# A mixture-of-experts tail on one core: four gathers ahead in place of eight, and the expert number read at another place

## The chip, the cores and the metric

The kernel runs on one core of a Trainium2 chip. The metric is the device time of one launch in microseconds; less is better. The input is a batch of 8 images of 64 channels and 16 by 16 pixels, 2048 pixels or tokens in all.

## The reference, cut to what matters

Four residual stages follow each other: a deformable convolution, a recurrent scan over the 256 pixels of each image, a second deformable convolution, and a mixture of eight experts of which each token uses two. The change touches the last stage alone:

```python
logits = flat @ router_w.T                       # flat: 2048 tokens x 64
probs = jax.nn.softmax(logits, axis=-1)
topk_probs, topk_idx = jax.lax.top_k(probs, 2)
topk_probs = topk_probs / (jnp.sum(topk_probs, axis=-1, keepdims=True) + 1e-09)
h1 = jnp.einsum('nc,ehc->neh', flat, w1)         # 8 experts, 64 -> 682
h3 = jnp.einsum('nc,ehc->neh', flat, w3)
h = jax.nn.silu(h1) * h3
y = jnp.einsum('neh,ech->nec', h, w2)            # 682 -> 64
out = jnp.einsum('ne,nec->nc', gates, y)
```

## The kernel before, in words

The stages run one after the other. In the last one the 4096 pairs of token and expert are sorted by expert into NT = 39 tiles of 128 rows, each of one expert. The normalised tokens lie in a table in device memory, `xrows`, 256 bytes a row (a high and a low half in 16 bits each).

GpSimd (POOL) moves the rows. `fetch(t)` (L1156 to L1162) gathers the 128 rows of tile t by their indices into slot t of `xg`, which has room for every tile, and raises the semaphore `m_g{t % AHEAD}`. `spread(t)` (L1164 to L1168) waits until the result of tile t is in `ybuf` (`m_ys`) and scatters it to `yrows`. GpSimd issues AHEAD gathers first, and then, for each t, `fetch(t + AHEAD)` and `spread(t)`. What GpSimd issues goes in that order: a gather that stands behind a scatter is issued after the scatter. From AHEAD on a gather also waits until TensorE has used tile t - AHEAD (`m_xtp`).

TensorE's order is written out by hand. In turn t of its loop (L746 to L754) it does:

- `first(t)`: 8 matmuls of 341 columns in two groups of four (m = 0 into `duo0`, m = 1 into `duo1`), the hidden layer of tile t. Between the groups it calls `expert(t + 1)`, a read of tile t + 1's expert number from the table `etab` into a register of TensorE's sequencer (L685: a load and two register instructions).
- `turn_tokens(t + 1)` (L692): waits for the gather of tile t + 1 and transposes its rows.
- `turn_hidden(t - 1)` (L720): six transposes of the gated hidden layer of tile t - 1.
- `second(t - 2)` (L733): twelve matmuls of 128 columns, the output of tile t - 2.

ScalarE copies the transposed tokens (L1050), computes Silu of the first half (L1058) and casts the transposed hidden layer (L1067, twice a tile). VectorE gates (L1615), forms the low half of the hidden layer (L1624, twice a tile), and last adds up the two column groups of the output, `rows_out(t - 2)` (L1630), which releases `spread(t - 2)`. In turn t VectorE does these for tiles t, t - 1 and t - 2, in that order. After the last scatter has landed, the rows are read back, weighted, summed, transposed and stored.

Of the kernel before, what the change touches and what calls it, by code (L numbers as in the profile page):

```python
# [84 lines left out]
NT = (2 * B * T + E * (TILE - 1)) // TILE  # L85
NP40 = NT + 1
DUMP = 5120
AHEAD = 8
BIG = 2.0 ** 100
RND = 1.5 * 2.0 ** 23  # L90

# [1 line left out]
def build(nc, x, consts, conv_w, conv_b, sample_w, bn, lstm_u, lstm_v, lstm_b, router, w13, w2, out):  # L93
    with ExitStack() as ctx:
# [132 lines left out]
        def s(name):  # L227
            if name not in S:
                S[name] = sem(name)
            return S[name]  # L230
# [10 lines left out]
        for n in ("ld_const", "ld_mean", "ld_x", "ld_conv", "ld_lstm", "ld_w", "ld_late",  # L241
# [9 lines left out]
                  "m_y", "m_ys", "m_rows", "m_yld", "m_gate", "m_mix", "m_sum", "m_tr",  # L251
                  *[f"m_g{k}" for k in range(AHEAD)],
                  "m_out", "st_out"):
# [128 lines left out]
        def _(pe):  # L382
# [243 lines left out]
            for n in range(STEPS):  # L626
                r, t = n // W, n % W
# [55 lines left out]
            def expert(t):  # L683

                return pe.value_load(etab[0:1, t:t + 1], min_val=0, max_val=E - 1)  # L685

            def turn_tokens(t):

                pe.wait_ge(s(f"m_g{t % AHEAD}"), 16 * (t // AHEAD + 1))
                if t > 0:  # L690
                    pe.wait_ge(s("m_xts"), t)
                nc.tensor.transpose(bank[4][:, 0:64].bitcast(F16), xg[:, t, :], ident16[:, :])\  # L692
                    .then_inc(s("m_xtp"), 1)

            def first(t):

                e = owners[t]

                n = HID // 2
                pe.wait_ge(s("m_xts"), t + 1)  # L700
                for m in range(2):
                    if t > 0:
                        pe.wait_ge(s(("m_silu", "m_hid")[m]), t)
                    for half in range(2):
                        for part in range(2):
                            at = 2 * SLOT + part * EW + m * HID + half * n
                            mm = nc.tensor.matmul(duo[m][:, half * 512:half * 512 + n], xts[:, t % 3, :],  # L707
                                                  w16[:, bass.ds(e * SLOT + at, n)],
                                                  start=(part == 0), stop=(part == 1))
                    mm.then_inc(s("m_h"), 1)  # L710
                    if m == 0 and t + 1 < NT:
                        owners.append(expert(t + 1))

            def turn_hidden(t):

                pe.wait_ge(s("m_hid"), t + 1)
                for b in range(EB):
                    if t > 0 and b % 4 == 0:
                        pe.wait_ge(s("m_hl"), 2 * t - 1 + b // 4)
                    mm = nc.tensor.transpose(bank[6 + b // 4][:, b % 4 * 128:b % 4 * 128 + 128],  # L720
                                             htok[:, t % 2, b * 128:b * 128 + 128], ident[:, :])
                    if b in (3, EB - 1):
                        mm.then_inc(s("m_ht"), 1)

            def second(t, e):

                if t > 0:
                    pe.wait_ge(s("m_ys"), t)
                for b in range(EB):
                    if b % 4 == 0:  # L730
                        pe.wait_ge(s("m_hl"), 2 * t + 1 + b // 4)
                    for part in (hh, hl):
                        mm = nc.tensor.matmul(bank[5][:, 0:2 * C],  # L733
                                              part[:, t % 3, b * 128:b * 128 + 128],
                                              w216[:, bass.ds(e * HP + (2 * HP + b * 128), 128)],
                                              start=(b == 0 and part is hh), stop=(b == EB - 1 and part is hl),
                                              skip_group_check=True)
                mm.then_inc(s("m_y"), 1)
# [5 lines left out]
            owners = [expert(0)]  # L744
            turn_tokens(0)
            for t in range(NT + 2):  # L746
                if t < NT:
                    first(t)
                    if t + 1 < NT:
                        turn_tokens(t + 1)  # L750
                if 1 <= t <= NT:
                    turn_hidden(t - 1)
                if t >= 2:
                    second(t - 2, owners[t - 2])  # L754
# [325 lines left out]
        def _(gp):  # L1080
# [75 lines left out]
            def fetch(t):  # L1156

                if t >= AHEAD:
                    gp.wait_ge(s("m_xtp"), t - AHEAD + 1)
                gp.indirect_dma_start(xg[:, t, :], None, xrows[:, :],  # L1160
                                      bass.IndirectOffsetOnAxis(ap=xidx[:, t:t + 1], axis=0))\
                    .then_inc(s(f"m_g{t % AHEAD}"), 16)  # L1162

# [5 lines left out]

            for t in range(AHEAD):  # L1170
                fetch(t)
# [563 lines left out]
```

## Time and profile before

| | us |
|---|---|
| median of 3 runs | 848.35 |
| lowest and highest of them | 847.96 and 851.75 |
| the profiled execution | 851.75 |
| its span, first to last instruction | 849.0 |

The profiled execution is the slowest of the three; 2.75 us of it lie outside its span. In the rows below, PE is TensorE's matmul row and PEld its weight load, DVE is VectorE, ACT is ScalarE, POOL is GpSimd. An instruction with x4 behind it is four in a row, merged. The ends of matmuls are modelled, and matmuls overlap, so distances between starts say more than durations. Brackets at the end of a row give the idle time of that engine before it and what ended it.

### The profile page before, as it was taken

Reading aid. Unit: us, or ns where it says so; the run is one execution under the profiler, and the core shown is the slowest. Engines: PE = TensorE matmul, PEld = TensorE weight load, DVE = VectorE, ACT = ScalarE, POOL = GpSimd, SP = SyncE. Lnnn points to the kernel's source line nnn. Section 1 sums busy time; section 2 is a strip of 40 time slices with the busy share of each in tenths; the row PEclk is TensorE's granted clock in tenths of the full one; section 3 lists DMA queues with packets and bytes.
Section 4 is the critical chain, followed back from the end, with each engine's and each line's share of the span. In section 5 each row is a group of like instructions: output and inputs, shape, how many; then the busy total and the mean of one; then the engine's idle time right before and its main releaser. Section 6 shows DMA issues by size and latency. Waiting matters only on the chain.

```text
span 849.0 us, 16095 instructions
## 1 busy us (share of the span) xinstructions
PE 671.9 (79%) x5341; PEld 529.2 (62%) x5341; DVE 503.5 (59%) x1661; ACT 422.4 (50%) x1477; POOL 237.2 (28%) x209
## 2 busy tenths in 40 slices
PE   5799998767777766777888899768999845999992
PEld 3378796555566555556656666556889733777771
DVE  4588884456554655664334434446988566777773
ACT  3477674233333555553344444455677522666660
POOL 0677672000000000000022000007787014666641
PEclk9899998555555555555555555557999956999996
DMA  9900000000000000000000000000000000111102
GB/s 217 221 2 2 2 2 1 2 1 0 2 1 1 2 0 2 1 1 1 1 1 1 1 2 0 2 1 1 2 2 2 2 25 15 23 24 23 23 17 79
DMA packets 12769, 14.97 MB, mean 18 GB/s; under 512 B 5873, under 2 KB 8626, under 8 KB 12690
## 3 DMA queue, kind: packets, MB, share of 16 engines
q1 hardware_dynamic: 9906, 11.26, 5.7%
q0 software_dynamic: 2496, 2.56, 1.4%
q8 instruction: 45, 0.74, 0.4%
q14 instruction: 34, 0.28, 0.1%
q10 hardware_dynamic: 288, 0.13, 0.1%
HBM read 11.62 MB, written 2.33 MB: 16 GB/s over the span
## 4 chain that ended last, share of the span: by engine, by line
PE 57%; DVE 17%; ACT 12%; issue 10%; DMA 2%; DVEq 1%; POOL 0%; SPq 0%; POOLq 0%; ACTq 0%
PE duo L707 6%; DVE bank L1475 6%; PE duo L632 5%; PE bank L632 5%; PE bank L474 5%; PE duo L422 5%; DVE hr L1479 4%; ACT duo L1005 4%; ACT bank L1009 4%; PE bank L457 4%; PE duo L634 3%; PE bank L634 3%; PE bank L720 3%; PE bank L733 3%; PE duo L457 2%
## 5 line engine op out<-in xcount | busy, mean ns | idle before, releaser
L1106 POOL TENSOR_TENSOR st<-tent,tentx 128x768 f32<-128x768 f32 x72 | 112.0, 1584 | 174.2 <-DVE tentx L1249 126.3
L1475 DVE TENSOR_TENSOR_SCAN bank<-duo,scan_add 64x24 f32<-64x24 f32 x256 | 52.8, 206 | 126.7 <-ACT duo L1005 126.3
L1106 POOL TENSOR_TENSOR st<-sq 128x768 f32<-128x768 f32 x9 | 13.5, 1527 | 307.9 <-DVE sq L1464 307.9
L636 PE MATMUL bank<-hr,lv 64*64 64x8 f32 x512 | 91.6, 251 | 0.0
L632 PE MATMUL bank<-hr,lv 64*64 64x8 f32 x256 | 48.6, 261 | 51.9 <-DVE hr L1479 51.8
L632 PEld LDWEIGHTS bank<-hr,lv 64*64 64x64 f32 x256 | 36.5, 202 | 81.6 <-DVE hr L1479 81.6
L632 PE MATMUL duo<-hr,lv 64*64 64x8 f32 x256 | 48.6, 261 | 46.7 <-DVE hr L1479 46.4
L636 PEld LDWEIGHTS bank<-hr,lv 64*64 64x64 f32 x512 | 84.4, 223 | 0.0
L632 PEld LDWEIGHTS duo<-hr,lv 64*64 64x64 f32 x256 | 36.5, 202 | 76.5 <-DVE hr L1479 76.3
L1479 DVE SCALAR_TENSOR_TENSOR hr<-tog,bank 64x8 f32<-64x8 f32 x256 | 39.6, 155 | 73.5 <-ACT bank L1009 73.5
L474 PE MATMUL bank<-zw,shi 128*128 128x128 f16 x576 | 78.9, 219 | 0.8 <-ACT osb L851 0.5
L474 PE MATMUL bank<-zw,hid 128*128 128x128 f16 x576 | 78.9, 219 | 0.0
L1257 DVE SCALAR_TENSOR_TENSOR hid<-bank,shi 128x512 f16<-128x512 f32 x96 | 64.8, 686 | 16.8 <-ACT shi L841 16.2
L841 ACT ACTIVATE shi<-bank 128x512 f16<-128x512 f32 x96 | 57.2, 596 | 28.2 <-PE bank L457 27.4
L1005 ACT ACTIVATE duo<-duo 64x16 f32<-64x16 f32 x128 | 19.6, 153 | 102.4 <-PE duo L634 102.3
L707 PE MATMUL duo<-w13s,st 128*128 x312 | 59.9, 315 | 9.8 <-issue 8.9
L1005 ACT ACTIVATE duo<-bank 64x16 f32<-64x16 f32 x128 | 19.6, 153 | 93.9 <-PE bank L634 93.6
L457 PE MATMUL bank<-ident,st 128*128 128x128 f32 x384 | 59.6, 279 | 2.3 <-DVE hid L1257 2.1
L474 PEld LDWEIGHTS bank<-zw,shi 128*128 128x128 f16 x576 | 56.3, 98 | 1.8 <-DVE hid L1257 1.5
L474 PEld LDWEIGHTS bank<-zw,hid 128*128 128x128 f16 x576 | 56.3, 98 | 1.5
L1615 DVE SCALAR_TENSOR_TENSOR hid<-duo,wsc,st 128x682 f32<-128x682 f32 x39 | 36.2, 928 | 29.0 <-ACT st L1058 23.4
L1009 ACT ACTIVATE bank<-bank 64x8 f32<-64x8 f32 x256 | 37.6, 147 | 29.8 <-DVE bank L1475 2.2
(240 smaller groups left out, 1586.0 us busy)
## 6 DMA issues: line engine op xcount, KB each, us to landing
w13s<-w SPq DMA_DIRECT2D x16, 320.0 KB
w2s<-w SPq DMA_DIRECT2D x4, 320.0 KB
st<-yrows SPq DMA_DIRECT2D x2, 512.0 KB, 4.4
st<-xrows,xidx POOLq DMA_INDIRECT x39, 2.5
yrows<-st,yidx POOLq DMA_INDIRECT x39, 2.2
samw<-sample_w SPq DMA_DIRECT2D x2, 288.0 KB, 4.1
xs<-x SPq DMA_DIRECT2D x2, 256.0 KB, 4.6
xrows<-st SPq DMA_DIRECT2D x1, 512.0 KB, 2.6
```

The costliest lines, as they stand in the source:

```text
L457: mm = nc.tensor.transpose(bank[3 + g % RING][:, k * 128:k * 128 + 128], st[m % 2][:, t, tap, half * 128:half * 128 + 128], ident[:, :])
L474: mm = nc.tensor.matmul(bank[6][:, lo:lo + 2 * C], part[:, place(p, h), k, :], zw[p][:, half, tap, :, :].rearrange("p k c -> p (k c)"), st ...
L632: nc.tensor.matmul(both[:, 0, t, :], lv[:, C:2 * C], prev, start=False, stop=True, skip_group_check=True)
L636: nc.tensor.matmul(go, lv[:, 2 * C:3 * C], prev, start=False, stop=True, skip_group_check=True).then_inc(s("l_o"), 1)
L707: mm = nc.tensor.matmul(duo[m][:, half * 512:half * 512 + n], xts[:, t % 3, :], w16[:, bass.ds(e * SLOT + at, n)], start=(part == 0), stop ...
L841: nc.scalar.activation(shi[:, place(m % 2, g), :, :].rearrange("p k n -> p (k n)"), bank[3 + g % RING][:, :], ACT.Copy, scale=SSCALE / (1 ...
L1005: nc.scalar.activation(gate_in[:, 1:3, :], both, ACT.Tanh).then_inc(s("l_act"), 1)
L1009: nc.scalar.activation(tcell[:, :], cell[:, :, 2], ACT.Tanh, scale=0.5).then_inc(s("l_tc"), 1)
L1106: nc.gpsimd.tensor_tensor(st[p][:, t, k:k + KG, :].rearrange("p k (y x) -> p k y x", x=16), ty, tx, ALU.mult)\
L1257: nc.vector.scalar_tensor_tensor(out=slo[:, place(m % 2, g), :, :].rearrange("p k n -> p (k n)"), in0=bank[3 + g % RING][:, :], scalar=SSC ...
L1475: nc.vector.tensor_tensor_scan(cell[:, :, :].rearrange("p b k -> p (b k)"), gates, scan_add[:, :, :].rearrange("p b k -> p (b k)"), 0.0, A ...
L1479: nc.vector.scalar_tensor_tensor(out=hr[:, n % (2 * W), :], in0=tog[:, :], scalar=1.0, in1=tcell[:, :], op0=ALU.add, op1=ALU.mult).then_in ...
```

## The change

AHEAD goes from 8 to 4. `first` gets the expert number as an argument, and the read of the next one stands in the loop behind `first`, ahead of `turn_tokens(t + 1)`, and no longer between the two groups of four matmuls.

```diff
-AHEAD = 8
+AHEAD = 4
...
-            def first(t):
-
-                e = owners[t]
+            def first(t, e):
...
                     mm.then_inc(s("m_h"), 1)
-                    if m == 0 and t + 1 < NT:
-                        owners.append(expert(t + 1))
...
                 if t < NT:
-                    first(t)
+                    first(t, owners[t])
                     if t + 1 < NT:
+                        owners.append(expert(t + 1))
                         turn_tokens(t + 1)
```

Lines behind the edit move up by up to three in the changed file (L707 becomes L705, L720 becomes L716, L733 becomes L729, L1160 becomes L1157, L1167 becomes L1164).

GpSimd's queue at the start of the last stage, before. `DMA st0<-xrows,xidx` is a gather, `DMA yrows<-st1,yidx` a scatter (`xg` and `ybuf` are views of the tiles `st0` and `st1`).

```order
98 L1160 DMA st0<-xrows,xidx 128x128 [waits m_idx,m_xrow]
99 L1160 DMA st0<-xrows,xidx 128x128 x7
100 L1160 DMA st0<-xrows,xidx 128x128 [waits m_xtp,m_idx]
101 L1167 DMA yrows<-st1,yidx 9216x64 [waits m_ys]
102 L1160 DMA st0<-xrows,xidx 128x128 [waits m_xtp]
```

The same place now:

```order
98 L1157 DMA st0<-xrows,xidx 128x128 [waits m_idx,m_xrow]
99 L1157 DMA st0<-xrows,xidx 128x128 x3
100 L1157 DMA st0<-xrows,xidx 128x128 [waits m_xtp,m_idx]
101 L1164 DMA yrows<-st1,yidx 9216x64 [waits m_ys]
102 L1157 DMA st0<-xrows,xidx 128x128 [waits m_xtp]
```

Nine gathers (tiles 0 to 8) stood ahead of the first scatter, and now five (tiles 0 to 4). The gather behind the scatter of tile k was that of tile k + 9, and is now that of tile k + 5.

TensorE's queue in the middle of the loop, turn 4, before (TENSOR_LOAD is the read of the expert number, ISA a register instruction):

```order
2796 L707 MATMUL duo0<-w13s,st1 128x341
2797 L685 TENSOR_LOAD etab
2798 L685 ISA x2
2799 L707 ISA [waits m_hid]
2800 L707 MATMUL duo1<-w13s,st1 128x341
2801 L707 ISA
2802 L707 MATMUL duo1<-w13s,st1 128x341
2803 L707 ISA
2804 L707 MATMUL duo1<-w13s,st1 128x341
2805 L707 ISA
2806 L707 MATMUL duo1<-w13s,st1 128x341
2807 L692 MATMUL bank4<-ident16,st0 128x128 [waits m_xts,m_g5]
```

The same place now:

```order
2796 L705 MATMUL duo0<-w13s,st1 128x341
2797 L705 ISA [waits m_hid]
2798 L705 MATMUL duo1<-w13s,st1 128x341
2799 L705 ISA
2800 L705 MATMUL duo1<-w13s,st1 128x341
2801 L705 ISA
2802 L705 MATMUL duo1<-w13s,st1 128x341
2803 L705 ISA
2804 L705 MATMUL duo1<-w13s,st1 128x341
2805 L685 TENSOR_LOAD etab
2806 L685 ISA x2
2807 L692 MATMUL bank4<-ident16,st0 128x128 [waits m_xts,m_g1]
```

The read moved from ahead of the second group of four to behind it, next to the transpose that waits for the gather. Nothing else changes its place, and the number of instructions on each engine stays as it was.

## Rows read from the trace of the kernel before

**Rows 1.** The page: busy time by engine, and the granted clock in 40 slices.

```profile
PE 671.9 (79%) x5341; PEld 529.2 (62%) x5341; DVE 503.5 (59%) x1661; ACT 422.4 (50%) x1477; POOL 237.2 (28%) x209
PEclk9899998555555555555555555557999956999996
```

**Rows 2.** Busy time by stretch: start:end, length, engines, clock, DMA share, GB/s.

```profile
714.80:834.30 119.50, 106.13 (x1043) 82.76 (x1040) 82.82 (x156) 74.86 (x153) 70.79 (x73) 1.00 0.10 22
590.00:680.00 90.00, 85.06 (x969) 75.82 (x969) 70.87 (x117) 61.75 (x143) 55.42 (x40) 1.00 0.01 2
680.00:714.80 34.80, 13.39 (x80) 10.42 (x81) 24.32 (x79) 6.15 (x10) 7.68 (x8) 0.51 0.06 19
```

**Rows 3.** The token transposes of the loop, L692, and TensorE's waits there.

```profile
L692 PE MATMUL bank<-ident,st x34: 216/219/220, 724.5 to 823.3; 128*128 128x128 f16 x34
...
PE duo L707 <- issue: 7.8, 33, 0.3
...
PE bank L692 <- DMA st<-xrows,xidx: 4.7, 1, 4.7
```

**Rows 4.** Timeline of all engines, one turn of the loop, start, us, engine, work.

```profile
784.38 0.22 PE L692 MATMUL bank<-ident,st 128*128 128x128 f16 x1
784.49 0.85 PE L720 MATMUL bank<-ident,hid 128*128 128x128 f32 x6
785.17 0.83 PE L733 MATMUL bank<-w2s,zw 128*128 x12
785.21 0.86 ACT L1067 CAST zw<-bank 128x512 f16<-128x512 f32 x2 [0.31 <-PE bank L720]
785.83 1.02 DVE L1624 TENSOR_TENSOR zw<-bank,zw 128x512 f16<-128x512 f32 x2 [0.26 <-ACT zw L1067]
785.84 0.74 PE L707 MATMUL duo<-w13s,st 128*128 x4
786.76 0.76 PE L707 MATMUL duo<-w13s,st 128*128 x4 [0.18 <-issue]
786.76 0.28 DVE L1630 TENSOR_REDUCE st<-bank 128x64 f32<-128x128 f32 x1
787.33 0.98 POOL L1167 DMA_INDIRECT yrows<-st,yidx  x1 [0.79 <-DVE st L1630]
787.35 0.22 PE L692 MATMUL bank<-ident,st 128*128 128x128 f16 x1
788.62 0.97 POOL L1160 DMA_INDIRECT st<-xrows,xidx  x1 [0.30 <-issue]
```

**Rows 5.** The same timeline where the loop starts: TensorE and POOL.

```profile
711.30 2.51 PE L707 MATMUL duo<-w13s,st 128*128 x8 [0.46 <-ACT st L1050]
...
721.52 0.22 PE L692 MATMUL bank<-ident,st 128*128 128x128 f16 x1
...
722.66 0.97 POOL L1160 DMA_INDIRECT st<-xrows,xidx  x1 [0.30 <-issue]
...
724.36 0.99 POOL L1167 DMA_INDIRECT yrows<-st,yidx  x1 [0.72 <-DVE st L1630]
...
725.66 0.96 POOL L1160 DMA_INDIRECT st<-xrows,xidx  x1 [0.30 <-issue]
```

**Rows 6.** TensorE where the loop ends, tile 38, with no read behind it.

```profile
823.29 0.22 PE L692 MATMUL bank<-ident,st 128*128 128x128 f16 x1
...
824.73 1.33 PE L707 MATMUL duo<-w13s,st 128*128 x8
825.89 0.82 PE L720 MATMUL bank<-ident,hid 128*128 128x128 f32 x6
```

**Rows 7.** From issue to landing, L1160: the loop's 30 gathers.

```profile
L1160 POOL DMA_INDIRECT st<-xrows,xidx x30: 965/969/974, 722.7 to 809.6; - x30
...
DMA to landing us min/median/max: 2.4/2.5/3.6
```

**Rows 8.** DMA view, 1.2 us from a gather's issue (728.72) on.

```profile
q8 instruction: 1, 0.02, 7.2%
...
st<-xrows,xidx POOLq DMA_INDIRECT x1, 3.4
```

**Rows 9.** DMA view, 1.3 us around another gather's issue (785.57).

```profile
st<-xrows,xidx POOLq DMA_INDIRECT x1, 2.5
```

## The prediction

> **What bounds the kernel now.** I read the page first: TensorE is busy for 79% of the span, more than any other engine, and its clock is at the low level in the middle slices, the recurrent scan, which the change leaves alone [rows 1]. The change lies in the last stage, so the next view is the busy time by stretch. Between 714.8 and 834.3 us TensorE is busy 106 of 119.5 us, at a granted clock of 1.00, that is 2.4 GHz [rows 2]. The third view is the list of that loop's token transposes (L692), one per tile: 34 of them, tiles 5 to 38, start between 724.5 and 823.3 us, and none of them waits. The only transpose of the stage that waited for a gather is that of tile 0 (4.7 us) [rows 3]. With the starts from the timeline, 721.52 for tile 4 and 823.29 for tile 38, a tile takes (823.29 - 721.52) / 34 = 2.99 us [rows 5, 6]. The fourth view is the timeline of one turn [rows 4]: TensorE goes from one group to the next without a wait for another engine. The one hole is 0.18 to 0.3 us ahead of the second group of L707, with "issue" as its cause [rows 3, 4]. So the loop is bound by TensorE's own queue, the read of the expert number in it. The gathers run far ahead: the one issued at 788.62, behind the scatter of tile 22, is that of tile 31, which is not wanted before nearly five tiles later.
>
> **The price of the read before.** From the first matmul of group m = 0 (785.84) to the transpose at 787.35 are 1.51 us [rows 4]. In the turn of tile 38, which has no read, the same eight matmuls take 825.89 - 824.73 = 1.16 us [rows 6]; what follows there is L720, since there is no further tile. So the read costs 0.35 us of TensorE's time per tile, and TensorE alone needs 2.99 - 0.35 = 2.64 us.
>
> **Part one, AHEAD 8 to 4.** No instruction is added. What changes is which scatter a gather stands behind on GpSimd. Before, the gather of tile k + 9 stood behind the scatter of tile k; now it is the gather of tile k + 5. The scatter waits for L1630, which adds up tile k in turn k + 2, after the casts (L1067) and the subtractions (L1624) of tile k + 1. So I follow the chain from a token transpose, in the rows of one turn [rows 4]:
>
> - transpose at 784.38 (tile 25), casts at 785.21, L1624 at 785.83, L1630 at 786.76, scatter of tile 22 at 787.33: 2.95 us;
> - the gather behind it is issued at 788.62: 1.29 us more. Sum 4.24 us.
> - Where the loop begins the same chain is 721.52 (tile 4) to 724.36 (scatter of tile 1) to 725.66: 4.14 us [rows 5]. The other turns lie between these two, and I take 4.18.
> - From issue to landing the loop's 30 gathers took 2.4 to 3.6 us with a median of 2.5 [rows 7]. They are of two kinds: about one in four takes 3.0 or more, as the one issued at 728.72, beside a packet of the instruction queue, with 3.4 [rows 8]; the others are near the one at 785.57 with 2.5 [rows 9]. Three parts 2.5 and one part 3.4 give 2.72.
> - From landing to transpose: tile 0's gather landed shortly before its transpose, and I take 0.06.
>
> Sum: 4.18 + 2.72 + 0.06 = 6.96 us from the transpose of tile k + 3 to that of tile k + 5, two tiles later. TensorE now takes 2 x 2.99 = 5.98 us for two tiles, so the chain wins, by 0.98 us for two tiles, and a tile takes 3.48 us. Each transpose then waits some 0.85 us for its gather (3.48 - 2.64).
>
> It begins at once. The gather of tile 5 takes the place that tile 9's had, issued at 722.66; with 2.78 us it is ready at 725.44, and tile 5's transpose would want it at about 721.52 + 2.99 = 724.51. That of tile 6 is issued at 725.66 and ready at 728.44 [rows 5]. Tiles 5, 7, 9, ... and 6, 8, 10, ... are two chains side by side. Tile 38 is the last of the even one, 16 pairs behind tile 6: 728.44 + 16 x 6.96 = 839.80. Before it was 823.29 [rows 6]. The difference is **16.5 us**. What comes after tile 38's transpose is as before, since no gather is left, and neither turn has a read.
>
> The ends of this term: with 2.5 us for every gather the pair takes 6.74 us and tile 6 is ready at 728.22, so 836.06 and +12.8. With one gather in two at 3.4 (2.95) it is 7.19 and 728.67, so 843.71 and +20.4. That is far for a median of 2.5; one in three (2.8) gives 7.04, 728.52 and +17.9. I take the middle.
>
> The Trainium skill, DMA: Bandwidth & Descriptors, section "Anatomy of one DMA — SWDGE (gpsimd) path", states a fit for a DMA issued by GpSimd: 2.0 us plus its bytes over 436 thousand per us. A gather moves 128 rows of 256 bytes, 32.8 KB, so an estimate by that page is 2.08 us. The trace does not agree: its shortest in the loop is 2.4 [rows 7].
>
> **Part two, the read behind the second group.** The same 38 reads are made, each with its two register instructions, and the queue is passed by four matmuls. The nearest row for its price at the new place is the price at the old one, 0.35 us. The other end is nothing: if the transpose behind it waits for a gather anyway, the read runs in that wait, and 0.85 us of wait cover 0.35. I take nothing, as the chain of part one holds no step of TensorE ahead of its transpose. A gain by the read alone is excluded as long as the chain binds; the second group is done 0.35 us earlier, VectorE's gating (L1615) too, but the casts and L1624 still wait for transposes behind the gather. If the cover were gone the read would cost what it did, so again no change. At the loop's start the clock is low, eight matmuls take 2.51 us in place of 1.33 and show no hole [rows 5, 6], so nothing is to be had there either.
>
> **Sum.** Against the profiled execution: 851.75 + 16.5 = 868.2. It is the slowest of three runs; against the median, 848.35 + 16.5 = **864.9 us**.
>
> **The rivals.**
>
> 1. The chain from transpose to scatter shrinks when TensorE has to wait, as nothing else is queued on the other engines; then nothing is lost, 848 to 850 us. It would have to fall from 4.18 to 5.98 - 2.78 = 3.20 us, by 0.98. Against it: in the turn shown, the casts waited for TensorE (0.31 us idle), L1624 for the casts (0.26), the scatter for L1630 (0.79) [rows 4]; each follows its predecessor and not a queue, so little can shrink.
> 2. The other side, faster: the gathers come in time and the read, now next to a short transpose, hides behind matmuls that are still queued. Then every turn is worth 2.64 us: 34 x 0.35 = 11.9 us less, 836.5 us. It decides if a pair's chain falls under 5.3 us, which is 1.7 less than the rows say, and for the read there is no sign of cover: four queued matmuls did not cover it before [rows 4].
> 3. The clock falls to 1.2 GHz because TensorE idles in every turn. For it: in the stretch before the loop, where TensorE was busy 13 of 35 us, the granted clock is 0.51. Against it: the loop and the second convolution have 1.00 throughout [rows 2], and the idle time of 0.85 us a turn comes between groups of 2.64; no stretch here has that pattern. If it came, a tile would cost twice 2.64: 34 x (5.28 - 2.99) = +78, 926 us; a part of the loop at that level, so much less.
> 4. A gather lands much sooner, now that fewer are ahead of it, say in 2.1 us, below every row of the loop. The pair takes 4.18 + 2.1 + 0.06 = 6.34 us, tile 6 is ready at 727.82, tile 38 at 829.26: +6.0, 854.3 us. But in the loop they were issued three us apart already, so no gather was held up by another. By the figure of the page named above it would come out so.
>
> **How the numbers follow.** Forecast 0.85, rivals 0.04, 0.03, 0.04 and 0.04. A measurement of this kernel can tell about 0.5% (4.2 us) from no change. Forecast, rival 3 and rival 4 are all slower by more: 0.93. Within: 0.04. Faster: 0.03. The range holds the forecast alone, 0.85: from 847.96 + 11.5 = 859.5 (the low end of the landing time, and 1.3 us for what the faster gating may give at the start) to 851.75 + 17.9 = 869.7. I give 859.5 to 869.7.
>
> **What would show it.** In the profile after: token transposes with an idle time of 0.6 to 1.5 us ahead of them, ended by the gather, from tile 5 on; a mean distance of 3.4 to 3.55 us between them; no hole ahead of the second group of L705; from transpose to gather 4.1 to 4.3 us; clock 1.00 from about 715 to 850; GpSimd's gather 2.5 to 2.7 us ahead of the transpose that uses it. The prediction is wrong if transposes don't wait (rivals 1 and 2), if groups of L705 take 1.3 us each (rival 3), or if the landing is under 2.3 us (rival 4).

## The result, and the profile after

| | before | after |
|---|---|---|
| median, us | 848.15 (4 runs) | 868.75 (4 runs) |
| lowest to highest | 847.67 to 851.75 | 866.28 to 869.38 |
| the profiled execution | 851.75 | 870.4 |
| its span | 849.0 | 868.5 |

The changed kernel takes 1.0233 times as long, with a 95% interval of 1.0208 to 1.0259 (this ratio is taken over more runs than the table's four). The medians of the table are 20.6 us apart, where 16.5 were forecast. The time lies in the range given. The page after, the lines that answer to [rows 1]:

```profile
PE 672.0 (77%) x5341; PEld 528.9 (61%) x5341; DVE 508.4 (59%) x1661; ACT 422.1 (49%) x1477; POOL 237.2 (27%) x209
...
PEclk8899997555555555555555555569999659999996
```

TensorE is busy for the same 672 us in a longer span, so the 20 us are waits. The list of waits from 705 us on names them (who waited, for whom, us in total, times, longest):

```profile
PEld bank L692 <- DMA st<-xrows,xidx: 40.3, 30, 4.8
...
PE bank L692 <- DMA st<-xrows,xidx: 29.2, 25, 4.7
...
POOL st L1157 <- issue: 8.8, 29, 0.3
```

Before, only tile 0's transpose waited for a gather [rows 3]. Now the list has 25 of 39, for 29.2 us in all, by the rows of the matmuls. Tile 0's 4.7 us are among them, and six of the others are holes of 0.15 to 0.28 us, no longer than the read's; waits of 0.8 us or more stand ahead of 18 of the 34 transposes from tile 5 on, 23.3 us in all. The timeline shows two turns in a row, and what the forecast had wrong in them:

```profile
780.82 0.23 PE L692 MATMUL bank<-ident,st 128*128 128x128 f16 x1 [1.28 <-DMA st<-xrows,xidx]
...
781.64 0.86 ACT L1064 CAST zw<-bank 128x512 f16<-128x512 f32 x2 [0.29 <-PE bank L716]
...
782.25 1.02 DVE L1621 TENSOR_TENSOR zw<-bank,zw 128x512 f16<-128x512 f32 x2 [1.47 <-ACT zw L1064]
782.27 1.33 PE L705 MATMUL duo<-w13s,st 128*128 x8
...
783.19 0.28 DVE L1627 TENSOR_REDUCE st<-bank 128x64 f32<-128x128 f32 x1
...
783.75 0.99 POOL L1164 DMA_INDIRECT yrows<-st,yidx  x1 [1.80 <-DVE st L1627]
783.78 0.22 PE L692 MATMUL bank<-ident,st 128*128 128x128 f16 x1 [0.18 <-issue]
...
785.04 0.97 POOL L1157 DMA_INDIRECT st<-xrows,xidx  x1 [0.30 <-issue]
...
787.48 0.10 PEld L692 LDWEIGHTS bank<-ident,st 128*128 128x128 f16 x1 [1.25 <-DMA st<-xrows,xidx]
787.48 0.23 PE L692 MATMUL bank<-ident,st 128*128 128x128 f16 x1 [0.90 <-DMA st<-xrows,xidx]
```

The chain is there as forecast, step for step as in [rows 4]: transpose 780.82, casts 781.64, L1621 782.25, L1627 783.19, scatter 783.75 (2.93 us), gather 785.04 (1.29 more), and the transpose two tiles later at 787.48, 2.44 us behind the issue. Sum 6.66 us, with a quick gather. But the two turns are not alike. The first takes 2.96 us and ends with a transpose whose gather had already landed: its hole of 0.18 us is "issue", the read. Only the second, of 3.70 us, waits for its gather.

Not every gather was that quick. The line's view gives, for the 31 gathers issued between 720 and 830 us, the time from issue to landing (min, median, max):

```profile
L1157 POOL DMA_INDIRECT st<-xrows,xidx x31: 968/968/973, 720.7 to 828.1; - x31
...
DMA to landing us min/median/max: 2.3/2.5/4.2
```

The one that took 4.2 us was issued at 812.87, and a window of 3.8 us behind its issue has a packet of the instruction queue in it, as the slow gather of [rows 8] had:

```profile
q8 instruction: 1, 0.02, 2.3%
```

Late gathers are in both traces; before, nobody waited for them. That the packet makes them late is not shown: of the nine late ones of tiles 5 to 38 here, five have such a packet between issue and landing and four have none, and before, the gather issued at 740.67 had one and landed after 2.5 us. From tile 4's transpose (719.40) to tile 38's (842.80) are 123.4 us, before 101.8: 21.6 us more for 34 tiles, 3.63 us a tile and not 3.48. (The loop began 2.1 us earlier in this execution, which is why the span grew by 19.5.)

### The profile page after: what moved, and what is told of

Its sections match the earlier page's. It is cut to its first block, busy times and chain, and to the rows that moved or that the text cites. A ratio compares the mean times of both kernels' runs of the same rounds, so it can differ in the third digit from the quotient of the medians.

```text
span 868.5 us, 16095 instructions
## 1 busy us (share of the span) xinstructions
PE 672.0 (77%) x5341; PEld 528.9 (61%) x5341; DVE 508.4 (59%) x1661; ACT 422.1 (49%) x1477; POOL 237.2 (27%) x209
## 3 DMA queue, kind: packets, MB, share of 16 engines
q0 software_dynamic: 2496, 2.56, 1.4%
## 4 chain that ended last, share of the span: by engine, by line
PE 47%; DVE 20%; ACT 11%; issue 10%; DMA 7%; POOL 2%; DVEq 1%; SPq 1%; POOLq 0%; ACTq 0%
DMA st<-xrows,xidx 6%; DVE bank L1472 6%; PE duo L632 5%; PE bank L632 5%; PE bank L474 4%; DVE hr L1476 4%; PE duo L422 4%; ACT duo L1002 4%; ACT bank L1006 4%; PE duo L634 3%; PE bank L634 3%; PE bank L457 3%; PE duo L705 3%; DVE hid L1254 2%; PE duo L598 2%
## 5 line engine op out<-in xcount | busy, mean ns | idle before, releaser
L1621 DVE TENSOR_TENSOR zw<-bank,zw 128x512 f16<-128x512 f32 x78 | 39.9, 553 | 34.9 <-ACT zw L1064 34.9
L705 PE MATMUL duo<-w13s,st 128*128 x312 | 55.1, 322 | 0.9 <-ACT st L1047 0.9
L1164 POOL DMA_INDIRECT yrows<-st,yidx x39 | 38.4, 985 | 58.9 <-DVE st L1627 58.9
```

## The experiments

Two theories at the start. A: the gathers' chain through GpSimd's queue is the whole loss. B: the read's new place, next to the wait for the gather, gives the 4 us above the forecast. Each ratio below is to the kernel before, run beside it on the same chip (medians from 850.1 to 851.7 us there).

**Each half alone.** The kernel before with AHEAD 4, the read in its old place:

```diff
-AHEAD = 8
+AHEAD = 4
```

> Half of the change alone: AHEAD 4, the read of the expert number stays between the two groups of four matmuls. Theory A (the gathers' chain through GpSimd costs all of it, the place of the read nothing): 867 to 870 us, the token transposes wait for their gathers as in the changed kernel, mean distance of tiles 3.55 to 3.65 us. Theory B (of the 20.6 us lost, the 4 above the forecast come from the read, which now stands next to the wait for the gather): 863.5 to 866 us.

Measured 870.55 us, ratio 1.0232 (1.0204 to 1.0260), the same as the whole change. Then the read alone, AHEAD 8:

```diff
...
-                    if m == 0 and t + 1 < NT:
-                        owners.append(expert(t + 1))
...
                     if t + 1 < NT:
+                        owners.append(expert(t + 1))
                         turn_tokens(t + 1)
```

> The other half alone: AHEAD 8, the read behind the second group. Theory A: 847 to 849.5 us, no transpose but tile 0's waits for a gather, and the hole of the read stands in the token transpose's place, about 0.3 us a tile. Theory B: 851 to 853 us.

Measured 848.78 us, ratio 0.9994 (0.9980 to 1.0008). The waits of its loop:

```profile
PEld bank L692 <- issue: 18.5, 36, 0.6
...
PE bank L692 <- issue: 5.2, 23, 0.3
```

The hole went from L707 [rows 3] to the transpose; where it shows, it kept its size (7.8 us in 33 holes before, 5.2 in 23 here), and a tile takes 3.00 us. A holds, B falls: the number of gathers ahead makes the loss, the place of the read nothing.

**Slots or place in the queue?** One more gather ahead, in the changed kernel:

```diff
-AHEAD = 4
+AHEAD = 5
```

> The changed kernel with AHEAD 5: the gather behind the scatter of tile k is that of tile k + 6, wanted three turns and not two after the transpose that starts the chain. Theory A: the chain of 4.2 + 2.5 to 3.9 us has three turns of 2.99 = 8.97 us, so nothing waits: 847.5 to 850 us. A rival (each gather less in flight costs its share, 20.6 us over four steps): about 863 us.

Measured 849.25 us, ratio 0.9987 (0.9977 to 0.9997). And four slots, with each scatter issued one turn of the loop later:

```diff
                 if t + AHEAD < NT:
                     fetch(t + AHEAD)
-                spread(t)
+                if t > 0:
+                    spread(t - 1)
+            spread(NT - 1)
```

> The changed kernel with AHEAD 4 kept, but each scatter issued one turn of GpSimd's loop later, so that the gather of tile k + 5 stands behind the scatter of tile k - 1 and the rule that a gather waits for its slot's transpose is the same. Theory A (the place behind the scatter is what costs, not the number of slots): 847.5 to 850.5 us. Rival (four slots are too few, the wait for a transpose holds the gather): 866 us or more.

Measured 849.34 us, ratio 0.9990 (0.9974 to 1.0006). In both no transpose of the loop waits for a gather: the list has the read's holes ahead of the transposes' matmuls and nothing else, here for five ahead; with the later scatter they are the same 5.3 us, 23 times.

```profile
PE bank L692 <- issue: 5.3, 23, 0.4
```

The gathers of the loop still took up to 3.9 us. So it isn't the number of gathers in flight, nor the wait for a slot's transpose: a gather that stands one scatter earlier is in time. Five ahead are as good as eight.

**The law, one step further.** Three ahead, in the changed kernel:

```diff
-AHEAD = 4
+AHEAD = 3
```

> The changed kernel with AHEAD 3: the gather behind the scatter of tile k is that of tile k + 4, wanted one turn after the transpose that starts the chain, so that the whole chain stands in every turn. Theory A at clock 1.00: 4.2 + 2.7 = 6.9 to 7.0 us a tile, 35 tiles, 868.8 - 21 + 35 x 4.0 = 988 us; if the granted clock is at the low level in much of the loop, the transposes in the chain are slower and a tile takes up to 7.6 us, 1010 us. A rival that the cost grows evenly with each gather less: 890 us.

Measured 994.83 us, ratio 1.1715 (1.1672 to 1.1758). The chain stands in every turn. From the timeline, three transposes, and the loop's window (us, busy times, clock):

```profile
799.91 0.29 PE L692 MATMUL bank<-ident,st 128*128 128x128 f16 x1 [3.12 <-DMA st<-xrows,xidx]
...
802.59 2.49 PE L705 MATMUL duo<-w13s,st 128*128 x8
807.55 0.23 PE L692 MATMUL bank<-ident,st 128*128 128x128 f16 x1 [2.47 <-DMA st<-xrows,xidx]
...
809.00 1.33 PE L705 MATMUL duo<-w13s,st 128*128 x8
814.24 0.29 PE L692 MATMUL bank<-ident,st 128*128 128x128 f16 x1 [3.91 <-DMA st<-xrows,xidx]
```

```profile
727.00:966.00 239.00, 143.31 (x894) 104.89 (x892) 73.75 (x133) 65.03 (x133) 65.60 (x68) 0.72 0.04 10
```

The turns take 7.64 and 6.69 us, and 7.18 on the mean from tile 4 to tile 38. With waits of 2.0 to 3.9 us in each, the granted clock goes to and fro between its two levels, 0.72 on the mean, and the eight matmuls take 2.49 us in one turn and 1.33 in the next.

**Is the read covered by the wait?** The changed kernel, with one read for all tiles. It leaves out the 38 reads of the loop, and every tile uses the weights of tile 0's expert, so only its time is of use:

```diff
-                        owners.append(expert(t + 1))
+                        owners.append(owners[0])
```

> The changed kernel (AHEAD 4) with the 38 reads of the loop left out: every tile uses the register that was read for tile 0, so the experts' weights are those of tile 0's expert and part of the computation is changed. The forecast's own claim (each transpose waits 0.85 us and covers the read): same as the changed kernel, 868 to 870 us. Theory C (after a late gather the next turn starts with its gather already there, there the read is not covered, and a turn's least time is 2.96 us and not 2.64): 1 to 3 us less, 865.5 to 868 us, and shortest distances between transposes of 2.6 to 2.7 us.

Measured 866.02 us, ratio 1.0196 (1.0167 to 1.0225) against 1.0233. The intervals overlap, so the total doesn't settle it. From tile 4's transpose to tile 38's are 120.7 us, against 123.4, but these are single executions with their own late gathers: four ahead with the read in its old place had 121.8. What does tell is the length of the short turns:

```profile
728.56 0.23 PE L692 MATMUL bank<-ident,st 128*128 128x128 f16 x1 [1.39 <-DMA st<-xrows,xidx]
...
731.18 0.22 PE L692 MATMUL bank<-ident,st 128*128 128x128 f16 x1
```

2.62 us in place of 2.96. So the read was not covered where a gather was in time; how much of the total that is stays open. With AHEAD 8 the same edit gives the price of the reads by themselves:

```diff
-AHEAD = 4
+AHEAD = 8
...
-                        owners.append(expert(t + 1))
+                        owners.append(owners[0])
```

> The same with AHEAD 8: the price of the reads by themselves, with no gather in the way (the experts' weights are those of tile 0's expert, so part of the computation is changed). By the forecast's rows 0.35 us a tile: 38 x 0.35 = 13 us, less a few turns at the low clock, so 835.5 to 839 us. A rival (another engine is close behind TensorE, so little is won): 844 us or more.

Measured 833.53 us, ratio 0.9814 (0.9778 to 0.9850), 2.55 us a tile in place of 2.99. GpSimd, one turn:

```profile
782.19 0.99 POOL L1164 DMA_INDIRECT yrows<-st,yidx  x1 [0.30 <-issue]
...
783.48 0.97 POOL L1157 DMA_INDIRECT st<-xrows,xidx  x1 [0.30 <-issue]
...
784.75 0.99 POOL L1164 DMA_INDIRECT yrows<-st,yidx  x1 [0.31 <-issue]
```

It waits for nobody: 784.75 - 782.19 = 2.56 us is the turn of its own queue. So the reads cost at least 0.44 us a tile, more than the 0.35 that I had read from the loop's end, and the next bound is GpSimd. (Here too every tile uses tile 0's expert.)

**A place where the read is free?** The read behind the hidden layer's transposes, AHEAD 8:

```diff
-AHEAD = 4
+AHEAD = 8
...
                     if t + 1 < NT:
-                        owners.append(expert(t + 1))
                         turn_tokens(t + 1)
                 if 1 <= t <= NT:
                     turn_hidden(t - 1)
+                if t + 1 < NT:
+                    owners.append(expert(t + 1))
```

> AHEAD 8, and the read behind the six transposes of the hidden layer, where TensorE's sequencer has the longest lead over the array: at that place in the trace of before its next register instruction starts 0.56 us ahead of the matmul that it belongs to, against 0.42 us at the old place. Theory: the hole shrinks by 0.1 to 0.25 us a tile, 840 to 846 us. Rival (the read costs the same at any place): 848 to 850 us.

Measured 850.47 us, ratio 1.0006 (0.9988 to 1.0025). My theory fell. The timeline of TensorE shows no hole at all by its own reckoning, and the turn is as long as ever:

```profile
781.83 0.22 PE L692 MATMUL bank<-ident,st 128*128 128x128 f16 x1
781.88 0.83 PE L716 MATMUL bank<-ident,hid 128*128 128x128 f32 x6
782.83 0.90 PE L729 MATMUL bank<-w2s,zw 128*128 x12
783.69 1.34 PE L705 MATMUL duo<-w13s,st 128*128 x8
784.86 0.22 PE L692 MATMUL bank<-ident,st 128*128 128x128 f16 x1
```

L729 starts 0.95 us behind L716's first, where it was 0.68 [rows 4], and L705 0.86 behind L729, where it was 0.67. TensorE's sequencer handles an instruction before the array gets to it (in the turn of [rows 4] L733's first register instruction starts 0.56 us ahead of L733's first matmul); this is its lead. What the read takes from it seems to be missing further on. That made a new theory, D: the loop is bound by the sequencer, and the way to win is to take instructions out of its queue. The same read behind the second group, AHEAD 8, without the check of its bounds:

```diff
-                return pe.value_load(etab[0:1, t:t + 1], min_val=0, max_val=E - 1)
+                return nc.values_load(etab[0:1, t:t + 1], engines=(mybir.EngineType.PE,), min_val=0, max_val=E - 1,
+                                      skip_runtime_bounds_check_because="etab is min(a count, E - 1)")
```

> AHEAD 8, the read behind the second group, without its two register instructions that check the number's bounds (the table is already limited to 0 to 7). In the trace of the changed kernel the read takes TensorE's sequencer 0.65 us from the load to the next instruction, 0.29 of it from the first of the two on. Theory D (the loop is bound by the sequencer's instructions, so what leaves its queue leaves the tile): 0.25 to 0.4 us a tile less until another queue binds, 835.5 to 840 us. Theory E (only the load's own latency counts, the checks lie under it): 847.5 to 850 us.

Measured 838.33 us, ratio **0.9866** (0.9828 to 0.9905), 2.71 us a tile. It beats both kernels. From the load to the sequencer's next other instruction are now 0.36 us, where they were 0.65: 0.29 us less in the sequencer, and 0.28 us less in the turn, as theory D has it. The trace of before agrees with D: in the turn at 784.38 us the sequencer starts an instruction every 0.12 to 0.13 us, 14 register instructions and four waits, some 2.3 us, and with the 0.65 us of the read that is the turn of nearly 3 us. One load for 13 tiles' numbers, AHEAD 8, so three in all:

```diff
-                return pe.value_load(etab[0:1, t:t + 1], min_val=0, max_val=E - 1)
+                n = min(13, NT - t)
+                _, values = nc.values_load_multi_w_load_instructions(
+                    etab[0:1, t:t + n], engines=(mybir.EngineType.PE,), min_val=0, max_val=E - 1,
+                    skip_runtime_bounds_check_because="etab is min(a count, E - 1)")
+                return list(values)
...
-            owners = [expert(0)]
+            owners = expert(0)
...
-                        owners.append(expert(t + 1))
+                        if t + 1 == len(owners):
+                            owners.extend(expert(t + 1))
```

> The same, and one load reads the numbers of 13 tiles, so the loop has 2 loads in place of 38; the whole computation is done. Theory D: as with one read for all tiles, the loop is then bound by GpSimd's queue at 2.55 us a tile (0.98 + 0.30 + 0.97 + 0.30), 832.5 to 836 us, so it beats both kernels. Rival (a load of 13 numbers holds the sequencer 13 times as long, or the register instructions of more live numbers cost): 842 us or more.

Measured 841.15 us, ratio 0.9896 (0.9867 to 0.9925): better than before, but not than the last. The loads (ns: min, median, max), and the turn that holds one of them:

```profile
L686 PEldq TENSOR_LOAD <-etab x3: 1300/3114/3138, 702.4 to 777.3; - x3
```

```profile
780.61 0.22 PE L696 MATMUL bank<-ident,st 128*128 128x128 f16 x1 [2.62 <-issue]
780.73 1.43 PE L720 MATMUL bank<-ident,hid 128*128 128x128 f32 x6
781.96 1.49 PE L733 MATMUL bank<-w2s,zw 128*128 x12
783.24 1.83 PE L709 MATMUL duo<-w13s,st 128*128 x8
784.90 0.22 PE L696 MATMUL bank<-ident,st 128*128 128x128 f16 x1
```

The other turns take 2.55 us, as hoped. A load of 13 numbers in the loop takes 3.1 us, though (the first, at 702.4 us, ahead of the loop, took 1.30), TensorE stands for 2.62 us, and the clock is low for the turn behind it (5.3 and 4.3 us for those two). Last, the single load without its check (AHEAD 8, the load as in the last but one) behind the hidden layer's transposes:

```diff
...
                     if t + 1 < NT:
-                        owners.append(expert(t + 1))
                         turn_tokens(t + 1)
                 if 1 <= t <= NT:
                     turn_hidden(t - 1)
+                if t + 1 < NT:
+                    owners.append(expert(t + 1))
```

> AHEAD 8, one number per load, no bounds instructions, and the load behind the six transposes of the hidden layer, where the sequencer's lead over the array is largest. Theory: the load of 0.30 us then lies under queued transposes nearly always, so a tile takes 2.55 to 2.65 us in place of 2.71 with the load behind the second group, 833 to 836.5 us. Rival (the sequencer's own instructions bind at any place, as the read with its bounds showed): 837.5 to 840 us, as with the load behind the second group.

Measured 840.67 us, ratio 0.9856 (0.9833 to 0.9878), 2.71 us a tile at this place too. The place of a read moves nothing, here as with the check. The rival that I gave is the one that held.

## Why the prediction was right, and where it was off

**What bound the kernel before**: TensorE's own order, right; that the hole of 0.2 to 0.3 us is the read, right in its cause. "The read costs 0.35 us" was too small: at least 0.44. The turn of tile 38, from which I took it, gave the matmuls' time without the read, but not what the read takes from the sequencer's lead for the groups behind. By theory D, borne out by the two reads without their check, the price is the sequencer's 0.65 us a tile, of which GpSimd's turn of 2.56 us lets only 0.44 show; no run shows more than that.

**Part one, the chain**, was right in its mechanism: both halves apart, five ahead, the later scatter and three ahead say so. But the signs named for it came only in part: 13 of 34 transposes had idle time of 0.6 to 1.5 us ahead of them and five had more, the mean distance was 3.63 us and not 3.4 to 3.55, and the clock was not 1.00 throughout. Its terms: 4.18 us from transpose to gather was 4.23 (2.93 or 2.94 + 1.29), the mean landing of 2.72 was 2.73 over tiles 5 to 38, and 0.06 to the transpose was 0.05. Summed as I summed it, with every landing equal, the new terms give 119.2 us from tile 4 to tile 38 in place of my 118.3.

**The step that failed** is "each transpose then waits some 0.85 us for its gather", and with it "I take nothing" for the read. I had two chains side by side and let each run for itself. They share TensorE's queue: with the read in it a turn whose gather was in time took about 2.96 us (2.89 to 3.09). When a late gather (3.1 to 4.2 us, 9 of 34) holds one chain, the other one's transpose comes right behind, its gather landed, its read not covered, and the delay passes on to it. I took the measured landings of tiles 5 to 38 and let each transpose start at the later of two times: 2.96 us after the last one, or 4.28 us and its landing after the one two tiles before. That gives 121.2 us, 2.0 more than the chains apart with equal landings. (The even chain alone, with its own landings, would have taken 118.0: its landings were the shorter ones, 2.66 us on the mean against 2.81 in the odd chain, which passed its delays on to it.) With 2.62 in place of 2.96 the same sum gives 120.5. So by this sum the uncovered reads are 0.8 us of the 2.7 by which one read for all tiles was shorter; the rest of that difference is late gathers and the clock.

**The rest, 2.2 us** (123.4 against 121.2), falls in the turns where the clock did: my rival 3 came true in small. With the 0.9 of the terms and the 2.0 above it makes up the 5.1 us between the 21.6 measured in the loop and the 16.5 forecast. A gather that landed after 3.9 us left TensorE idle for 2.38 us, and the turn behind it took 3.74 us:

```profile
745.47 0.23 PE L692 MATMUL bank<-ident,st 128*128 128x128 f16 x1 [2.38 <-DMA st<-xrows,xidx]
...
746.93 2.48 PE L705 MATMUL duo<-w13s,st 128*128 x8
```

```profile
745.00:749.50 4.50, 4.03 (x29) 2.94 (x30) 1.22 (x3) 1.95 (x4) 1.49 (x2) 0.71 0.04 8
838.00:843.00 5.00, 4.47 (x30) 3.53 (x31) 1.31 (x3) 1.92 (x4) 1.79 (x2) 0.66 0.14 16
```

At 838.5 us it is the same after 2.14 us of idling, and the turn behind it took 4.27 us; elsewhere the loop has 1.00. If these two turns stand in the sum with their 3.74 and 4.27 us, and the scatter in the first of them with its 0.44 us more (3.37 us behind its transpose, where the others have 2.93), the sum gives the measured 123.4. That it was the clock which made them long is read from these rows; no experiment took it apart.

**The other rivals.** Rival 1 (the chain shrinks by a us): it didn't shrink, 2.93 us from transpose to scatter in the middle, where all turns of before have 2.89 (the turn of [rows 4], 2.95, is one of the longest). Rival 2's price, the reads gone with no gather in the way, was 836.5 and came out at 833.5, but moving the read doesn't hide it. Rival 4 (a landing of 2.1 us): the shortest after was 2.3. The forecast missed the coupling and the clock, and that the time still lies in the range is in part luck: the upper end, 869.7, is 17.9 us above the slowest run of before, 851.75. On the median that the forecast of 864.9 was made from, the same 17.9 us would have ended at 866.3, below the 868.75 measured. And the 1.4 us of more late gathers in it didn't come: the mean landing was as forecast.

A later step deserves its sentence: the Trainium skill, DMA: Bandwidth & Descriptors, section "Latency and other measured facts", gives `tensor_load` a floor of about 600 ns. The trace doesn't agree for this table in on-chip memory, 0.30 us for one number; it is the load with its two check instructions that held the sequencer for 0.65, the pauses between them included (ns, changed kernel):

```profile
L685 PEldq TENSOR_LOAD <-etab x39: 296/302/497, 704.5 to 840.8; - x39
L685 PEldq FUSED_REGOPS  x39: 151/151/165, 705.1 to 841.2; - x39
L685 PEldq SEQ_ASSERT  x39: 18/18/24, 705.3 to 841.4; - x39
```

The measurement decides, and it pointed to the two checks, which turned out to be 0.28 us of a turn.

## What to carry to other kernels

Where gathers and scatters share one in-order queue, count how many turns lie between the event that releases the scatter and the use of the gather behind it, and compare the whole chain with that many turns: here 7 us against two turns of 3 cost 2.3%, against one 17%, against three nothing, and more depth than that bought nothing. With several such chains interleaved on one engine, sum them with the engine's least turn, since a late transfer in one delays the others. And where the engine's own sequencer sets the turn, as here, a register read in an inner loop is paid in the sequencer's time: moving it to two other places gained nothing, taking its two check instructions away gained 1.3%.

## What the runs showed of the hardware that I had not expected

- A load of 13 numbers into registers took 3.1 us twice in the loop against 0.30 for one: about 0.23 us for each further number there, so one large load saves little and stops the engine in one piece. The same load ahead of the loop took 1.30 us; why is open.
- The granted clock fell after single waits of 2.38, 2.14 and 2.62 us in loops that were busy otherwise, but not at waits of 0.9 and 1.28 us, nor at one of 2.06 us (tile 31 of the changed kernel). The length of the one wait doesn't decide it: with one read and four ahead the clock stayed at 1.00 at waits of 2.36 and 2.40 us (776.5 to 781.7 and 833.5 to 838.6 us), and was 0.69 from 735.0 to 740.5 us around one of 1.88; with four ahead and the read in its old place it was 0.73 around one of 1.61 (745.0 to 751.3 us).
- With no reads in the loop GpSimd's queue sets the turn: 0.98 and 0.97 us of issue with 0.30 us between them, 2.56 us for a gather and a scatter.
